# Both cross attentions: the value and output matrices multiplied per head on the chip, the attended contexts projected directly

### What does this kernel compute?

```python
def _mha(x, y, wq, wk, wv, li1_w, li1_b, ..., causal):      # first: H, D = 16, 32
    xn = _ln(x, lnx_g, lnx_b)
    yn = _ln(y, lny_g, lny_b)
    q = jnp.einsum('bsc,hcd->bhsd', xn, wq)
    k = jnp.einsum('btc,hcd->bhtd', yn, wk)
    v = jnp.einsum('btc,hcd->bhtd', yn, wv)
    a = jax.nn.softmax(jnp.einsum('bhsd,bhtd->bhst', q, k) * D ** (-0.5), axis=-1)
    ...
    o = jnp.einsum('bhst,bhtd->bhsd', a, v)
    o = o.transpose(0, 2, 1, 3).reshape(x.shape[0], x.shape[1], H * D)
    x_out = x + o @ li1_w + li1_b
    h = jax.nn.gelu(_ln(x_out, ln3_g, ln3_b) @ li2_w + li2_b, approximate=False)
    return x_out + h @ li3_w + li3_b

def _L1_xattn_ref(q, kv, Wq, Wk, Wv, Wo, bo):               # second: 16 heads of 64
    ...
    attn = jax.nn.softmax(scores, axis=-1)
    out = jnp.einsum('bhnm,bhmd->bhnd', attn, vh)
    out = out.transpose(0, 2, 1, 3).reshape(B, N, INNER)
    return out @ Wo + bo
```

### What does the change do?

The value matrix and the output matrix of each head are multiplied with each other ahead of the attention (`fold_outputs`, 16 small matmuls into several PSUM banks, copied by ScalarE to `wvo`). After the attention the divided contexts are multiplied by `wvo` directly, two heads at a time, eight matmuls of 128 x 112 x 128 for each token tile (`project_outputs`): the first tile right behind the last weighing, tiles 1 and 2 behind the spreading of the sums, tile 3 behind the last division. `outs` is laid out by token tile for this. `outputs` and its copies are gone. In the first attention the transposed values come from four matmuls (`transpose_values`), in the second they are loaded transposed (`L1_WvT`) in place of `L1_Wv`. The numbers of warming matmuls before both queries change (3 and 6 to 1 and 3), and those inside `outputs` are gone.

```diff
@@ -159,11 +159,11 @@
         wq2 = sb("wq2", [128, 512])
         li2x = sb("li2x", [128, 3 * 512])
         wkd = sb("wkd", [128, 8, 128])
-        wvd = sb("wvd", [128, HEADS * 64])
+        wvo = sb("wvo", [128, PAIRS, C])
         wk_raw = sb("wk_raw", [128, 4, CTX])
         wv_raw = sb("wv_raw", [CTX, 512])
         lny_g = sb("lny_g", [128, CTX])
-        fold = sb("fold", [CTX, 2, CTX])
+        fold = sb("fold", [CTX, CTX])
         attn_w = sb("attn_w", [128, C])
         gate0 = sb("gate0", [128, EXPERTS])
         gate1 = sb("gate1", [128, EXPERTS])
@@ -234,7 +234,7 @@
 
             sb3("place_of_P", [KP, 2, 2, 2, HALF])
             sb3("place_of_Qh", [128, BATCH, HQ])
-            outs = sb3("outs", [128, BATCH, HEADS, SEQ])
+            outs = sb3("outs", [128, TILES, 2, PAIRS, TP])
             sb3("place_of_Kh", [128, 3, HALF_KEYS])
             sb3("place_of_Kl", [128, 2, HALF_KEYS])
             mrow = sb3("mrow", [128, 2, HEADS, SEQ], f32r)
@@ -260,6 +260,7 @@
         combB, acc, tmp = big1, big2[:, 0, :], big2[:, 1:3, :]
 
 
+        valuesT = [wk_raw, wq2[:, :].rearrange("p (c k) -> p c k", c=8)]
         w_q1, w_k1, w_v1 = wA[:, 0:512], wA[:, 512:1024], wA[:, 1024:1536]
         w_a1 = [wA[:, 1536:2048], wA[:, 2048:2560], wA[:, 2560:3072]]
         halves = lambda x: x.rearrange("p (h q) -> p h q", h=2)
...
@@ -401,8 +405,8 @@
             r = row_groups(call)
             return PS[:, 8 - r:8, 0:HEADS // r * SEQ].rearrange("p r (c q) -> p r c q", q=SEQ)
 
-        TAIL_BANK = (4, 3)
-        HEAD_TOK = TOK - SEQ
+        WVO_BANKS = ((3, 4, 5, 6), (2, 3))
+        PROJECTED = (3 * TILES, 6 * TILES + 1)
 
         def lin_bank(j):
             return (j + 5) % 7
@@ -540,6 +544,8 @@
                     spread_inverses(b - 1, 0)
                 max_row(b + 1, 0)
             spread_inverses(BATCH - 2, 0)
+            sp.wait_ge(q0_ps, 1)
+            sp.dma_start(valuesT[1], d["L1_WvT"]).then_inc(heads_loaded, 16)
 
             def load_weights(call, e, j0, j1, loaded):
                 names = ("gp", "up", "dp") if call == 0 else ("W1", "W2")
@@ -586,10 +592,8 @@
 
             load_experts(0)
 
-            sp.wait_ge(tail_ps, 1)
             for o in range(2):
                 sp.dma_start(wkd[:, :, o * CTX:(o + 1) * CTX], d["L1_Wk"]).then_inc(heads_loaded, 16)
-                sp.dma_start(wvd[o * CTX:(o + 1) * CTX, :], d["L1_Wv"]).then_inc(heads_loaded, 16)
 
             sp.wait_ge(dn_ps, EXPERTS)
             load_y(0)
@@ -779,7 +783,7 @@
             pool.memset(mrow[:, :, :, :].bitcast(f32), 0.0).then_inc(mrow_zeroed, 1)
             cross(1)
 
-            pool.wait_ge(tail_ps, 2)
+            pool.wait_ge(proj_ps, PROJECTED[1])
             zero_pads(1)
             moe(1)
 
@@ -802,18 +806,13 @@
                 sc.wait_ge(lin_ps, lin.up())
                 sc.activation(dst, PS[:, lin_bank(lin.n - 1), 0:n], func, bias=bias).then_inc(lin_moved, 1)
 
-            def move_outputs(call):
-                pairs = 2 * (call + 1)
-                for c0 in range(pairs):
-                    for h2 in range(2):
-                        move_lin(big1[:, c0 + pairs * h2, 0:HEAD_TOK], HEAD_TOK)
-                if call == 0:
-                    load_table(2, ACT.Gelu)
-                sc.wait_ge(tail_ps, call + 1)
-                bank = TAIL_BANK[call]
-                sc.activation(big1[:, 0:2 * pairs, HEAD_TOK:TOK].rearrange("p (h c) q -> p h c q", h=2),
-                              PS[:, bank:bank + 2, 0:pairs * SEQ].rearrange("p h (c q) -> p h c q", q=SEQ),
-                              ACT.Identity).then_inc(tail_moved, 1)
+            def move_wvo(call):
+                groups = len(WVO_BANKS[call])
+                sc.wait_ge(wvo_ps, call + 1)
+                for r, bank in enumerate(WVO_BANKS[call]):
+                    ins = sc.activation(wvo[:, :, :].rearrange("p (k r) c -> p r k c", r=groups)[:, r],
+                                        PS[:, bank, 0:PAIRS // groups * C].rearrange("p (k c) -> p k c", c=C), ACT.Identity)
+                ins.then_inc(wvo_moved, 1)
 
             def heads_of_keys(call, bank, c):
 
@@ -1014,16 +1013,19 @@
             mlp("L0_xattn_a1_", COL_A1_LI2)
 
 
-            move_lin(wvd[:, 0:512], 512)
+            sc.wait_ge(valuesT_ps, 1)
+            sc.activation(valuesT[0][:, :, :], PS[:, 2, 0:4 * CTX].rearrange("p (c k) -> p c k", c=4), ACT.Identity) \
+                .then_inc(valuesT_moved, 1)
             keys(0, 0)
             keys(0, 1)
             keys(1, 0)
             keys(1, 1)
+            move_wvo(0)
 
             move_fm([(xn[:, :], "L0_xattn_a2_lnx_g", "L0_xattn_a2_lnx_b")])
             queries(0)
             cross(0, 32 ** -0.5)
-            move_outputs(0)
+            load_table(2, ACT.Gelu)
             mlp("L0_xattn_a2_", COL_A2_LI2)
 
 
@@ -1089,12 +1091,12 @@
                 experts(0, e)
 
 
+            move_wvo(1)
             move_fm([(xn[:, :], None, None)])
             keys_loaded(0)
             keys_loaded(1)
             queries(1)
             cross(1, 64 ** -0.5)
-            move_outputs(1)
 
 
             move_fm([(xn[:, :], None, None)])
@@ -1319,6 +1321,9 @@
                         v.wait_ge(maxima_stored, 16 * b)
                     v.tensor_copy(negT[:, :], PS[0:HQ_TILES, 4, 0:128]).then_inc(negT_ready, 1)
 
+                by_head = lambda x: x.rearrange("p (h q) -> p h q", h=PAIRS)
+                outs_of = lambda b: outs[:, b // 2, 0, :, b % 2 * SEQ:b % 2 * SEQ + SEQ]
+
                 def invert(b):
 
                     g = b + (BATCH - 1) * call
@@ -1330,8 +1335,7 @@
 
                 def divide(b):
                     v.wait_ge(rden_loaded, 32 * (b + 1 + (BATCH - 1) * call))
-                    v.tensor_tensor(outs[:, b, 0:8, :].rearrange("p h q -> p (h q)"), ostage[:, b % 2, :], rden[:, :],
-                                    ALU.mult).then_inc(o_out, 1)
+                    v.tensor_tensor(outs_of(b), by_head(ostage[:, b % 2, :]), by_head(rden[:, :]), ALU.mult).then_inc(o_out, 1)
 
                 low_queries_of_first()
                 for m in range(CHUNKS):
@@ -1356,8 +1360,7 @@
                 v.wait_ge(denb_ps, call + 1)
                 v.reciprocal(rden[:, :], PS[:, 7, 0:HALF]).then_inc(last_inverted, 1)
                 v.wait_ge(last_inverted, call + 1)
-                v.tensor_tensor(outs[:, BATCH - 1, 0:8, :].rearrange("p h q -> p (h q)"), ostage[:, (BATCH - 1) % 2, :],
-                                rden[:, :], ALU.mult).then_inc(o_out, 1)
+                v.tensor_tensor(outs_of(BATCH - 1), by_head(ostage[:, (BATCH - 1) % 2, :]), by_head(rden[:, :]), ALU.mult).then_inc(o_out, 1)
                 v.wait_ge(o_out, BATCH * (call + 1))
 
             last_inverted = sem("last_inverted")
@@ -1470,10 +1473,9 @@
                     v.tensor_tensor(wkd[:, 0:4, o * CTX:(o + 1) * CTX], wk_raw[:, :, :],
                                     wk_raw[:, :, 0:1].broadcast_to([128, 4, CTX]), ALU.subtract).then_inc(folded, 1)
                 g, b = (cols[0:CTX, COLS.index("L0_xattn_a2_lny_" + n):COLS.index("L0_xattn_a2_lny_" + n) + 1] for n in "gb")
-                for o in range(2):
-                    seq(v.tensor_scalar(fold[:, o, :], ident[0:CTX, 0:CTX], g, None, ALU.mult))
-                    seq(v.tensor_scalar(fold[0:1, o, :], ones64[0:1, :], cols[0:1, COLS.index("L0_xattn_a2_lny_g"):COLS.index("L0_xattn_a2_lny_g") + 1], -1.0, ALU.mult, ALU.mult))
-                    v.tensor_copy(fold[:, o, 0:1], b).then_inc(folded, 1)
+                seq(v.tensor_scalar(fold[:, :], ident[0:CTX, 0:CTX], g, None, ALU.mult))
+                seq(v.tensor_scalar(fold[0:1, :], ones64[0:1, :], cols[0:1, COLS.index("L0_xattn_a2_lny_g"):COLS.index("L0_xattn_a2_lny_g") + 1], -1.0, ALU.mult, ALU.mult))
+                v.tensor_copy(fold[:, 0:1], b).then_inc(folded, 1)
 
 
             def rest_of_stats():
@@ -1493,6 +1495,7 @@
             self_attention(0, between=stats_of_pair)
 
             mlp("L0_xattn_a1_li3_b", ta, rest_of_stats, True)
+            v.engine_nop().then_inc(projections_read, 1)
             layernorm(tc_, hat, False, True)
 
             affine(ta[:, :, :], hat[:, :, :], "L0_xattn_ln2_g", "L0_xattn_ln2_b")
@@ -1581,11 +1584,9 @@
 
 
             WARM_MLP = (2, 4)
-            WARM_QUERIES = (3, 6)
+            WARM_QUERIES = (1, 3)
             WARM_MOE = (6, 4)
             WARM_L1 = (3, 5)
-
-            WARM_OUTPUTS = (3, 1)
 
             def keep_warm(n, bank=0):
 
@@ -1777,8 +1778,35 @@
                 for c in range(4 + 4 * call):
                     linear([(wq[:, c * 128:(c + 1) * 128], xn[:, :])], TOK)
                 pe.wait_ge(heads_loaded, loaded)
-                pe.wait_ge(folded, 4)
+                pe.wait_ge(folded, 3)
                 pe.wait_ge(lin_moved, lin.n)
+
+            def transpose_values():
+
+                for c in range(4):
```

(94 more changed lines are left out.)

### What does the profiler show before the change?

The page is one execution under the profiler, slowest core; times in us unless marked ns, Lnnn a source line. Parts: engine busy times, 40 slices in busy tenths (PEclk is TensorE's granted clock), DMA queues, the critical chain, the costliest instruction groups (busy, mean ns, idle before and its releaser), DMA issues.

```text
span 738.1 us, 11895 instructions
## 1 busy us (share of the span) xinstructions
PE 666.0 (90%) x4388; PEld 414.8 (56%) x4388; DVE 473.2 (64%) x1096; ACT 421.2 (57%) x641; POOL 318.3 (43%) x223
## 2 busy tenths in 40 slices
PE   1977799999999999979999899999999998887994
PEld 1664346555555554648996565555555543545794
DVE  7988885666566622678773765657665611477875
ACT  3642465555555555136663877687768675252781
POOL 3224370222012000203654769878978895002471
PEclk9998858999999999989999989999999999999997
DMA  9601000000000000304431011201220010100520
GB/s 244 140 1 44 26 1 1 2 14 14 14 14 2 14 15 21 136 0 136 151 71 43 1 47 47 59 15 46 60 48 26 26 39 14 58 1 15 169 90 12
DMA packets 26091, 34.65 MB, mean 47 GB/s; under 512 B 9218, under 2 KB 15922, under 8 KB 26034
## 3 DMA queue, kind: packets, MB, share of 16 engines
q1 hardware_dynamic: 26034, 33.90, 16.6%
HBM read 33.39 MB, written 0.34 MB: 46 GB/s over the span
## 4 chain that ended last, share of the span: by engine, by line
PE 70%; DVE 15%; ACT 6%; issue 3%; DMA 2%; POOL 2%; SPq 1%; DVEq 0%; ACTq 0%; POOLq 0%
PE PS L1905 18%; PE PS L1884 14%; PE PS L1852 8%; PE PS L2052 6%; PE PS L2065 5%; DVE mx L1306 3%; PE PS L1612 3%; PE PS L1620 2%; PE PS L1594 2%; PE PS L1634 1%; ACT PS L973 1%; PE PS L1920 1%; DVE outs L1333 1%; PE PS L1690 1%; PE PS L1602 1%
## 5 line engine op out<-in xcount | busy, mean ns | idle before, releaser
L1306 DVE TENSOR_REDUCE mx<-PS 128x1 f32<-128x500 f32 (+2 forms) x352 | 209.9, 646 | 105.1 <-PE PS L1852 104.6
L953 ACT ACTIVATE P<-PS 125x896 f32<-125x896 f32 x192 | 168.8, 917 | 117.6 <-PE PS L1884 114.7
L1852 PE MATMUL PS<-Kh,Qh 64*128 64x500 f32 (+1 forms) x448 | 127.4, 382 | 4.1 <-DVE Ql L1290 1.6
L1852 PEld LDWEIGHTS PS<-Kh,Qh 64*128 64x128 f32 x448 | 71.6, 195 | 67.9 <-DVE mx L1306 35.5
L1884 PE MATMUL PS<-Ql,Kh 64*125 64x448 f32 x384 | 99.5, 409 | 2.0 <-ACT PS L973 1.9
L1884 PE MATMUL PS<-Qh,Kh 64*125 64x448 f32 x384 | 88.8, 371 | 0.0
L752 POOL TENSOR_TENSOR wl<-we,wh 128x1024 fp32r<-128x1024 f32 (+1 forms) x16 | 30.2, 1892 | 126.8 <-DVE wh L1403 126.8
L701 POOL TENSOR_TENSOR Kl<-Y,Kh 128x750 fp32r<-128x750 f32 x16 | 29.1, 1826 | 127.7 <-ACT Y L932 113.0
L1905 PE MATMUL PS<-P,craw 125*64 125x448 f32 x384 | 82.8, 552 | 0.0
L1905 PE MATMUL PS<-P,XX 125*64 125x448 f32 x384 | 82.7, 552 | 0.0
L1884 PE MATMUL PS<-Qh,Kl 64*125 64x448 f32 x384 | 79.6, 373 | 0.4 <-DMA Qh<-negT 0.4
(11 more groups left out here) (256 smaller groups left out, 1129.7 us busy)
## 6 DMA issues: line engine op xcount, KB each, us to landing
we<-in_W SPq DMA_DIRECT2D x16, 256.0 KB, 3.1
li2x<-maxima SPq DMA_DIRECT2D x8, 437.5 KB
rden<-inverses SPq DMA_DIRECT2D x28, 112.0 KB, 2.8
Y<-in_ctxT SPq DMA_DIRECT2D x8, 375.0 KB, 6.1
we<-in_gp SPq DMA_DIRECT2D x8, 256.0 KB, 2.8
we<-in_up SPq DMA_DIRECT2D x8, 256.0 KB, 3.3
we<-in_dp SPq DMA_DIRECT2D x8, 256.0 KB, 3.3
craw<-in_ctx SPq DMA_DIRECT2D x1, 2016.0 KB
```

The source lines that it names most:

```text
L953: sc.activation(P[:, n % 2, h2, :, :], PS[0:KP, 2 * h2:2 * h2 + 2, 0:HALF], ACT.Exp, scale=scale) \
L1306: v.tensor_reduce(dst, src, AX.X, ALU.max).then_inc(max_read[t], 1)
L1852: ins = pe.matmul(PS[:, max_bank(b, m, t), k * n:(k + 1) * n], q[:, r * 128:(r + 1) * 128], Kh[64 * t:64 * t + 64, b % 3, o:o + n], start= ...
```

### How long did it take before?

| | |
|---|---|
| time, median of 3 runs | 740.06 us (739.57 to 745.86) |
| profiled execution: its time, and the span of its profile | 739.77 us, 738.1 us |
| busy: TensorE, VectorE, ScalarE, GpSimd | 666.0 us (90%), 473.2 (64%), 421.2 (57%), 318.3 (43%) |
| chain of waits, shares of the span | PE 70%, DVE 15%, ACT 6%, issue 3%, DMA 2%, POOL 2% |
| products with `wvd` (L1999) | 128 records, 289.5 to 630.7 us |
| projections (L1620) on the chain of waits | 2.3% of the span |
| granted clock, 70 to 77.3, 77.3 to 83, 83 to 90, 90 to 105 us | 0.86, 0.58, 1.00, 0.58 |
| granted clock, 288 to 300, 391 to 410, 624 to 640 us | 1.00, 1.00, 0.89 |

### Did it help?

Run time went down by 0.69%.

Twenty executions of the changed kernel have a median of 736.42 us (730.87 to 742.05), twenty of the kernel before 740.2 us (738.3 to 749.37): ratio 0.9931, 95% interval 0.991 to 0.9952, or 5.1 us (3.6 to 6.7). The ratio is taken over the fast executions, which leaves out the slow one at 742.05 us; the medians of all twenty differ by 3.8 us, so the gain is some 4 to 5 us. The forecast was 730.0 us, 10.1 us less, and the measured median lies above its range of 725.5 to 734.5 us. The profiled execution took 733.78 us with a span of 732.1 us, 6.0 us less than the span before.

What follows compares the result with a forecast made beforehand. TensorE was taken to bound the kernel around both cross attentions, except in the tails, where VectorE's last division and additions end the stage; 7.5 + 1.0 + 1.3 + 0.3 = 10.1 us took 740.06 to about 730.0, range 725.5 to 734.5.

Steps and rivals of the forecast that it cites:

- Tail of the second attention: End of second cross attention: one projected tile follows the division, four additions set the end near 631.4; 7.5 us shorter.
- idle TensorE in the tails: Tails of both cross attentions: idle PE lowers the granted clock there too; part of the slower case, chance 0.02.
- Head of the first attention: Ahead of first queries: two of three warming products go, folding and transposed values come, tokens limit; at most about 1.3 us gained.
- a way to a slower kernel: First queries and maxima: clock stays low, some 14 us of matmul at half speed, about 743 us; slower had chance 0.02.
- Tail of the first attention: End of first cross attention: back-to-back additions end earlier, but the first tile's projection delays the sums; net 1.0 us gained.
- The two opposed terms: Tail of first attention: last addition 2.2 us earlier, against about 1.2 us for the first tile's projection before the sums' spreading.
- Head of the second attention: Ahead of second queries: three warming products of 0.75 us go, about 1.8 us of folding comes, tokens late; 0.3 us gained.
- the two small terms: Tail of the first attention, forecast 1.0 us gained, and head of the second attention, forecast 0.3 us gained.

Runs made afterwards that it cites:

- the unaltered kernel's second trace: The changed kernel once more without an edit: median 735.32 us, ratio 0.9894 (0.9846 to 0.9942) to the kernel before; traced execution 732.0 us.
- run 2: Not a label of any run: the text has these characters only in "can still run 2% slower", said of products in the first experts.

### Why was the prediction right in its direction and wrong in its size?

The main cause of the measured outcome: the change shortens the tail of the second cross attention, and that tail is nearly all of its net gain. With the change in the second attention alone the kernel took 0.9928 and, on another occasion, 0.994 of the time before; with the change in the first attention alone it took 1.0005 (0.9975 to 1.0034); the whole change took 0.9931 (0.991 to 0.9952), with medians of 740.2 us before and 736.42 us after. Of the 10.1 us forecast 4 to 5 us arrived, since TensorE ran stretches at its lower granted clock (0.50, 1.2 GHz of 2.4) at two places where the sum had it at full speed, and since one row that the sum used had such a stretch in it. The first of these places, ahead of the queries of the first attention, is where a forecast gain turned into a loss.

**Tail of the second attention, forecast 7.5 us: the order of work was right, the size was read from a disturbed row.** The forecast said that one projected tile would follow the last division, that four additions at 0.87 us each would then set the end, and that the last would start near 631.4; it started at 631.23. Against the 639.06 before, the forecast's own rows give 7.7 us where it wrote 7.5. From the spreading of the sums to the next self attention the profiled pair went from 19.84 to 12.36 us, 7.48 us less. But the 19.84 us hold 32 records of head products that took 4.41 us at a granted clock as low as 0.50, and 2.86 us at a granted clock of 1.00 in the kernel with only the first attention changed, whose second tail is the old one. Against that kernel's 18.37 us the tail gives 6.0 us. The old row was taken as the price of the work; 1.5 us of it were the clock.

**Behind that tail, forecast nothing: in five of six traces 1.5 to 3.5 us come back.** The forecast had named idle TensorE in the tails as a danger to the clock, but gave it no term in the sum. The shorter tail moves the self attention behind it, which the change does not touch, to another place behind TensorE's work. With the old tail it took 30.26 us in both traces; with the new one 31.86, 31.88, 31.95, 31.80, 33.75 and once 30.27 us. The low stretch is seen directly in the profiled pair: granted clock 0.51 where the first products run, which took 3.37 us instead of 1.78 on the chain. Five warming matmuls instead of three before this attention brought these products back to 1.78 us, but the low stretch came about 7 us further into the attention, which still took 31.80 us. That the new tail brings it is likely and not certain: four traces of the whole change (with different numbers of warming matmuls) have the loss, and of the two with only the second attention changed one has it and one does not, while neither of the only two traces with the old tail does; what calls it forth is not settled. In two of the six traces with the new tail the last experts also began at the lower clock and took 40.75 and 41.21 us instead of 38.4 to 38.5. Tail and attention together took 50.10 and 48.63 us with the old tail and 44.28 us in the mean with the new one: 5.1 us instead of 7.5.

**Head of the first attention, forecast 1.3 us gained: 1.9 us lost.** This is the step of the prediction that failed by most, and in its mechanism. The forecast counted the two warming matmuls taken away as 3.2 us of work saved, limited by the tokens' arrival. It left the products behind them at 3.26 us, and named the lower clock only as a way to a slower kernel, at the price of half speed for some 14 us. That danger came true in a smaller form. With one warming matmul the four query products took 5.17, 4.68, 6.12 and 5.69 us; with three, in four traces with and without the folding, 3.26 to 3.29 us. From the projections ahead of the head to the last maxima of the first batch it took 37.6 to 39.5 us (mean 38.95) with one and 36.8 to 37.3 us (mean 37.06) with three. The folding itself costs nothing visible: with it and three warming matmuls the stretch was the shortest of all, 36.84 us. The transposes ahead of the queries started 0.9 us earlier in the mean with one warming matmul, 14.8 against 15.6 us behind those projections, as soon as the first normalised tokens were there. But at the lower clock they took 1.22 us, against 0.55 to 0.69 us with three, so that the queries started only 0.3 us earlier, 16.8 against 17.1 us, and their 2.1 us of longer products were lost on top. The Trainium skill, in "TensorE: Matmul & The Clock Gate", section "Part 1: The HAM clock gate", says that the throttled state is the default and activity releases it, and that the hardware's observation is free-running, so that one kernel shows the transition at different places in different executions. The traces agree: in two executions of one and the same kernel the query products took 4.68 and 5.17 us.

**Tail of the first attention, forecast 1.0 us: 1.36 us.** The two opposed terms were right. Direct projection saves time behind the division; the first tile's products, placed ahead of the spreading of the sums, delay it by 1.18 us (forecast 1.2). All five traces with the new tail show 17.16 to 17.18 us, the three with the old one 18.53.

**Head of the second attention, forecast 0.3 us: 0.15 us** (7.59 to 7.44 us). The chain of waits goes through the normalised tokens there after the change, and no longer through the warming. Here three of six warming matmuls were taken away and the query products kept their time, 6.26 us before and 6.27 after.

**What was not the change, or is not shown to be.** In the profiled pair 1.06 us were gained ahead of all changed work, and 0.94 us were lost in the first experts, which the unaltered kernel's second trace did not lose. A further 0.82 us lie between the first tail and the experts, 0.7 of them in eight records of the products with `gate`, 1.68 us at a granted clock of 0.50 before and 0.97 us at 1.00 after. Three of the four traces with both attentions changed have the short time; the fourth and the four traces of the other kernels have 1.7 us. Whether the change brings this gain is open, and the forecast had no term for it. That the profiled pair differs by 6.0 us, near the 5.1 us of the ratio, is partly luck of these.

**The sum.** Each row was taken as fixed, and the clock had no term. From the 10.1 us the head of the first attention takes 3.2 us (1.3 forecast and 1.9 lost), the last self attention 1.6 and the clock in the row of the old tail 1.5; the two small terms give back 0.2. That leaves 4.0 us, beside 5.1 us by the ratio and 3.8 by the medians.

### What carries over to other kernels?

A warming matmul in front of a stage can be the price of that stage's clock and not work to be saved: two of three taken away ahead of the first queries cost 1.9 us, three of six ahead of the second queries cost nothing, and two more ahead of the last self attention gained nothing. So before taking one away, or shortening a tail that fed TensorE, ask what the next matmuls would take at the lower clock, and give that a term in the sum and in the range. Before a row is used as a price, compare its duration with the same kind of row at granted clock 1.00; a row that holds a slow stretch overstates what its removal gives, here 4.41 us against 2.86. Where a change has two parts, a kernel with each part alone shows which one pays: here one gave about 5 us and the other nothing.

### What did the runs show of the hardware?

- TensorE can be busy and stay at the lower clock. In the kernel before, the windows from 95 to 105 us, where it runs query products of 32 rows and maxima products of 64 rows, show:

```profile
95.00:105.00 10.00, 9.65 (x38) 4.92 (x34) 7.96 (x14) 8.47 (x21) 9.84 (x11) 0.50 0.01 2
```

  By the section "Part 1: The HAM clock gate" of the Trainium skill's "TensorE: Matmul & The Clock Gate", activity releases the throttle. Here TensorE was busy for 9.65 of 10.00 us, and for 10.00 of 10.00 after the change, at a granted clock of 0.50, so busy time as the profile counts it does not foretell the clock. The measurement decides.

- At a granted clock of 1.00 the same products can still run 2% slower for a whole stage. In the first experts 24 records on the chain took this after the change and, in the second line, before it:

```profile
343.66 4.96 PE PS L2049 x24
```

```profile
344.64 4.86 PE PS L2052 x24
```

  The state came in one of the eight traces for the first experts and in two for the last ones, in three different kernels; its cause is open.
